# Attention units with VectorE's masking and projection steps in another order

## What was changed

On VectorE, the masking of unit u + 3 now comes before the low part of a projection that was made in unit u - 1, and no longer after it. On all three engines, the first q projection moves from unit 2 to unit 3 and the second k projection from unit 5 to unit 4; the first k stays at unit 1 and the second q at unit 6. The instructions and their number stay the same.

```diff
-        PROJ_K, PROJ_Q = {1: 0, 5: 1}, {2: 0, 6: 1}
+        PROJ_K, PROJ_Q = {1: 0, 4: 1}, {3: 0, 6: 1}
...
             def group(g, last=False):
                 for u in range(UN):
+                    over, ahead = divmod(u + 3, UN)
+                    if not (last and over):
+                        masked(g + over, ahead)
                     if not last:
                         if u - 1 in PROJ_K:
                             k_low(g + 1, PROJ_K[u - 1], PROJ_BANK)
                         if u - 1 in PROJ_Q:
                             q_strips(g + 1, PROJ_Q[u - 1], PROJ_BANK)
-                    over, ahead = divmod(u + 3, UN)
-                    if not (last and over):
-                        masked(g + over, ahead)
```

## What the kernel has to compute

```python
h = _layernorm(x, axis=-1) * (1 + ca) + sa
q = (h @ Wq.T + bq).reshape(B, N, H, D).transpose(0, 2, 1, 3)   # k and v alike
scores = jnp.einsum('bhqd,bhkd->bhqk', q, k) * SCALE
scores = jnp.where(mask[None, None], NEG_INF, scores)
attn = jax.nn.softmax(scores, axis=-1)
out = jnp.einsum('bhqk,bhkd->bhqd', attn, v)
...
x = x + ga * (out @ Wo.T + bo)
```

## Baseline

| | |
|---|---|
| median of 3 runs | 436.95 us (434.76 to 438.79) |
| profiled execution: time, span | 430.11 us, 428.3 us |
| PE busy | 375.1 us (88%) |
| DVE busy | 304.5 us (71%) |
| ACT busy | 236.0 us (55%) |
| mean granted clock of TensorE | 0.96 |

### One profiled run, no edit

One profiled execution on the slowest core, in us unless ns is written; L12 is line 12 of the kernel. 1 busy time (PEld: TensorE's weight loads), 2 busy tenths in 40 slices (PEclk: granted clock), 3 DMA queues, 4 the chain that ended last, 5 costly groups with the idle time before them and its releaser, 6 DMA issues.

```text
span 428.3 us, 8587 instructions
## 1 busy us (share of the span) xinstructions
PE 375.1 (88%) x2808; PEld 323.1 (75%) x2808; DVE 304.5 (71%) x865; ACT 236.0 (55%) x516; POOL 110.8 (26%) x124
## 2 busy tenths in 40 slices
PE   4597888998888679999989998999999999999950
PEld 4484655665566468788868888999999999999950
DVE  4958568757777697727794267788888888888830
ACT  1345468757678363355413346666666666666720
POOL 5321251000000002000026606143434343433332
PEclk9999789989899989999989999999999999999995
DMA  8410620560000196298216234442423232323262
GB/s 238 192 51 1 171 79 2 169 227 2 0 2 2 16 385 252 59 428 334 99 32 253 101 41 84 79 62 49 65 49 70 49 66 44 73 41 73 33 148 25
DMA packets 21993, 44.39 MB, mean 104 GB/s; under 512 B 5340, under 2 KB 17884, under 8 KB 20672
## 3 DMA queue, kind: packets, MB, share of 16 engines
q1 hardware_dynamic: 14720, 32.22, 21.8%
q0 software_dynamic: 6832, 11.33, 14.2%
q10 hardware_dynamic: 416, 0.53, 0.3%
HBM read 33.48 MB, written 11.63 MB: 105 GB/s over the span
## 4 chain that ended last, share of the span: by engine, by line
PE 63%; DVE 20%; issue 6%; ACT 6%; POOL 1%; DMA 1%; ACTq 1%; DVEq 0%; POOLq 0%
PE ps L630 54%; DVE p_sb L1293 4%; PE ps L799 3%; PE ps L813 2%; DVE w_lo L1608 2%; ACT w_hi L1190 2%; DVE p_t L1303 2%; DMA wmod_first<-in_wmod 1%; ACT q_sub L1049 1%; DVE act_lo L1554 1%; DVE act_f L1540 1%; PE ps L922 1%; PE ps L786 1%; POOL acc L556 1%; DVE w_lo L1532 1%
## 5 line engine op out<-in xcount | busy, mean ns | idle before, releaser
L1608 DVE TENSOR_TENSOR w_lo<-w_raw,w_hi 128x768 fp32r<-128x768 f32 x72 | 69.0, 958 | 10.8 <-ACT w_hi L1190 8.1
L556 POOL DMA_INDIRECT acc<-y_out,of_slot x23 | 36.7, 1595 | 92.9 <-DVE y_out L1621 90.5
L1190 ACT ACTIVATE w_hi<-w_raw 128x768 fp32r x72 | 60.3, 837 | 0.0
L1058 ACT ACTIVATE p_sb<-p_sb,nmax 128x256 f32<-128x256 f32 (+1 forms) x128 | 47.5, 443 | 6.4 <-DVE nmax L1299 6.2
L1188 ACT ACTIVATE r_f<-ps 128x256 f32<-128x256 f32 (+1 forms) x75 | 25.1, 334 | 46.9 <-PE ps L630 44.7
L630 PE MATMUL ps<-xt_hi,w_hi 128*128 128x256 f32 x160 | 47.6, 297 | 1.6 <-DVE xt_lo L1520 0.9
L630 PE MATMUL ps<-xt_hi,w_lo 128*128 128x256 f32 x160 | 45.2, 283 | 0.0
L630 PE MATMUL ps<-xt_lo,w_hi 128*128 128x256 f32 x160 | 45.2, 282 | 0.0
L799 PE MATMUL ps<-ident,p_sb 128*128 128x128 f32 x192 | 29.5, 294 | 14.3 <-DVE p_t L1303 12.2
L1293 DVE CUSTOM_DVE_ANT_0 p_sb<-ps,mask 128x256 f32<-128x256 f32 (+1 forms) x128 | 37.9, 352 | 2.2 <-PE ps L786 0.9
L630 PE MATMUL ps<-xt_lo_odd,w_hi 128*128 128x128 f32 x140 | 38.6, 275 | 0.0
(11 more groups left out here) (246 smaller groups left out, 1010.5 us busy)
## 6 DMA issues: line engine op xcount, KB each, us to landing
w_raw<-in_experts SPq DMA_DIRECT2D x8, 1920.0 KB, 11.8
w_raw<-in_shared SPq DMA_DIRECT2D x2, 1920.0 KB, 9.3
slots_x<-zeros SPq DMA_DIRECT2D x8, 260.0 KB, 3.1
xg<-slots_x SPq DMA_DIRECT2D x8, 256.0 KB, 2.9
x_all<-in_x SPq DMA_DIRECT2D x4, 256.0 KB, 4.4
wmod_rest<-in_wmod SPq DMA_DIRECT2D x1, 1024.0 KB, 8.0
acc<-x_all SPq DMA_DIRECT2D x4, 256.0 KB, 12.2
acc<-y_shared POOLq DMA_DIRECT2D x1, 1024.0 KB
```

Source lines behind the costliest of these rows:

```text
L556: pool.indirect_dma_start(acc[:, :], bass.IndirectOffsetOnAxis(ap=of_slot[:, block, AT_TOKEN - C:AT_TOKEN - C + 1].bitcast(i32), axis=0), ...
L1058: last = act.activation(w, w, ACT.Exp, scale=SCALE, bias=nmax[:, u % SR, 2 * qt + i:2 * qt + i + 1])
L1190: act.activation(w_hi[:, tile, :], next_weights(2, eid, tile), ACT.Copy).then_inc(s_wh, 1)
L1608: dve.tensor_tensor(w_lo[:, tile, :], next_weights(2, eid, tile), w_hi[:, tile, :].bitcast(fp32), ALU.subtract).then_inc(s_wlo, 1)
```

## Timing with the edit

Slower: a run takes 2.0% more time than it did.

The changed kernel takes 442.1 us (median of 4 runs, 437.54 to 445.36) against 435.86 us (4 runs) before: the ratio is 1.0204, with a 95% interval of 1.0133 to 1.0274. It is slower.

A forecast was written before the change was run, and what follows sets the result against it. The prediction took PE, busy 21.94 of 25 us in the first three attention groups, as the limit, with only its waiting to be won. Sum: 436.95 - 2.5 - 2 + 1.5 = 434 us, range 429.5 to 438.5 (8 in 10).

The forecast's parts named there:

- Masking first wins 0.3 us at each of twelve places: VectorE, attention groups: masking starts 1.0 us earlier, the copy to p_t 0.3 us; twelve places give 3.6 us, 2.5 counted.
- New places win 2 us by spreading the projections: First k and q projections taken apart: half of PE's waits for k's low part go, projection units not adjacent; 2 us won.
- The wait for bank 7 at unit 4: Second k projection waits until VectorE has written q's strips: 0.9 us in each of three groups, 2.7 us, 1.5 counted lost.
- The way to slower that the prediction named: PE waits fully for q's strips at unit 4, next transposes at half clock: 3 x 2 us, 442 us; over 1% slower: 0.12.

## Afterwards

### Why the prediction was wrong

434 us were forecast, with 429.5 to 438.5 as the range; 442.1 us were measured, against 435.86 us before (ratio 1.0204). Three terms made the forecast: 2.5 us won by masking first, 2 us won by the new places, 1.5 us lost to a wait for bank 7.

**The main cause.** Masking takes VectorE about 1.4 us, and it now stands ahead of the low part of a projection, for which TensorE's next projection waits: a q projection needs k's low part, and a k projection needs bank 7, the PSUM bank of all projections, free of q's strips (VectorE's part of q). With the order changed alone, in the old places, the kernel is slower by a ratio of 1.0164 (1.012 to 1.0207); TensorE's weight loads wait 9.7 us for k's low part in place of 2.0 us. With only k's low part behind the masking the ratio is 1.0312 (1.0223 to 1.04), with only q's strips behind it 0.995. In the changed kernel itself the new places keep q projections away from k's low part, and the same lateness comes out at the second k projection: it waits 5.8 us in all (1.42, 1.42 and 3.00 us) for q's strips, against 1.1 us with the new places and the old order. Of the ratio of 1.0204 the places alone bring 1.0079 and the order on top of them 1.012 (roughly 1.004 to 1.021, an estimate from the two intervals).

How much of a loss is standing still and how much is slower matmuls can be read from the traces, one for each kernel. TensorE does the same 2808 matmuls in all of them:

| kernel | span, us | TensorE busy, us | not busy, us |
|---|---|---|---|
| before | 428.3 | 375.1 | 53.2 |
| changed | 443.6 | 380.5 | 63.1 |
| order alone | 438.3 | 375.1 | 63.2 |
| places alone | 437.4 | 378.2 | 59.2 |
| only k's low part behind the masking | 442.2 | 380.0 | 62.2 |
| only q's strips behind the masking | 428.5 | 375.1 | 53.4 |

In its trace the order alone costs standing still and nothing else: 10.0 us, of which the pauses ahead of q projections are 7.7 us (8.3 against 0.6 us). In the changed kernel's trace some two thirds of the difference are standing still (9.9 of 15.3 us), and the rest is longer matmuls at a lower granted clock. That trace is the slowest of four runs, so the shares in the median run aren't known from it.

**Masking first wins 0.3 us at each of twelve places.** This step failed in what it followed. It followed VectorE's copy of the transposed weights to p_t, for which TensorE's next transposes wait. That copy comes behind both steps and gains whichever stands first. The prediction priced the delay of the low part, about 1.1 us (1.4 us of masking less the 0.3 us by which VectorE starts earlier), only at unit 4. The row that should have stopped me was there: TensorE already waited 2.0 us in six for k's low part, so nothing was to spare and every delay of that step had to appear on TensorE. With the order alone changed, TensorE's six pauses there are 1.3 to 1.5 us each, where the longest before was 0.2 us. For q's strips alone the step was right: nothing stands close behind them in the old places, and that half of the order makes the kernel about 2 us faster (430.25 against 432.48 us, ratio 0.995, 0.9905 to 0.9995).

**New places win 2 us by spreading the projections.** Wrong in sign: with the places changed alone the kernel is slower, ratio 1.0079 (1.0039 to 1.0119), although TensorE's waits for k's low part vanished from its trace, and not only half of them as forecast. The q projection at unit 2 was not a burden on a crowded unit; it filled the time in which TensorE has to wait for the copy to p_t. Without it TensorE pauses 1.9 us there in each of three groups (1.91, 1.88 and 1.89 us in the changed kernel).

**The wait for bank 7 at unit 4.** The mechanism was right, the size was off: forecast as 0.9 us in each group and then cut to 1.5 us in all, it measured 5.8 us. Cutting it because TensorE had waiting there anyway was not backed by a row. Two of the three waits are 1.42 us; in the first group VectorE's step between the masking and q's strips (128 x 4 elements) took 1.80 us in place of 0.17 us, which makes the third 3.00 us.

**The way to slower that the prediction named**, TensorE waiting in full for q's strips at unit 4 and the pause pulling its clock down, 442 us, held in its first half in all three groups and in its second half in two: behind the waits of 1.42 us the projection's matmuls took 0.63 us each, in place of 0.39 us at full clock. That it names the measured 442 us is partly luck: it left out the pause of 1.9 us in the emptied unit, and its own sum, 436.95 + 3 x 2, is 443. The clock's share of the loss stays open. Behind the pauses of 1.9 us in the changed kernel the next projection ran at a granted clock of 0.50 (1.2 GHz) in two groups and of 1.00 (2.4 GHz) in one. With the pause partly filled by three extra matmuls it ran at full clock in all three, but with the second k projection back at unit 5 it did so in two of three behind the same pause unfilled. And the time with the pause filled, ratio 1.0156 (1.0005 to 1.0306), isn't separated from the changed kernel's. The Trainium skill's page "TensorE: Matmul & The Clock Gate", section "A second HAM failure mode: psum-queue depth-cycling", describes how short idles between groups of matmuls let the clock swing between its half and its full rate. The traces here agree as far as they show such swings, behind pauses of 0.84 to 2.0 us, but the same pause was followed by half clock in one group and by full clock in another.

### What to carry to other kernels

When two steps of one engine change places, ask of each who waits for its result next and how long that one waits now; the step whose reader already waits goes first, even if its input comes later and the engine stands idle for it. Ask it for each kind of step by itself: here k's low part belongs ahead of the masking and q's strips behind it, and only the two together hid that one half was a small gain. And before work is moved away from a crowded place, see what that engine will do there instead: a projection that seems to crowd a unit may be filling a wait.

### What was not expected of the hardware

A pause of TensorE of under 1 us can be followed by half clock: in the kernel before, transposes behind a wait of 0.84 us took 1.47 to 1.51 us in place of 0.85 us, in each of the three groups and not once, as the prediction had it. It doesn't always come: with k's low part first and q's strips behind the masking, the transposes behind a pause of 0.84 or 0.85 us ran at full clock in all three groups, as this row of the third shows.

```profile
116.76 0.85 PE L799 MATMUL ps<-ident,p_sb 128*128 128x128 f32 x6 [0.84 <-DVE p_t L1303]
```

So the granted clock adds a part to such pauses that a sum of waits doesn't hold; with the places changed alone it was 0.90, 0.80 and 0.81 over the three groups, where the kernel before had 0.85, 0.94 and 0.93.

A tiny step of VectorE can be held up while GpSimd works on large tiles. The row maxima's scaling took 1.80 us once, in the changed kernel's first group, while GpSimd ran a tensor_tensor over 128 x 1024 elements; in the other groups it took 0.17 us. It ended 0.02 us after GpSimd's operation. In six other kernels here, that of before among them, it also began while that operation ran, took 0.24 to 1.85 us, and ended 0.02 to 0.03 us behind it each time; the masking steps beside it kept their 0.42 us. With the order alone changed (1.85 us) the transposes behind it waited 2.49 us, and 0.84 and 0.85 us in the other two groups. That the one holds up the other is read from these times alone, no run was made for it.

```profile
60.37 2.35 POOL L515 TENSOR_TENSOR y_gated<-ga_b,bo_b 128x1024 f32<-128x1024 f32 x1 [10.92 <-DMA cb_b<-rows_dram]
...
60.94 1.80 DVE L1299 TENSOR_SCALAR nmax<-rmax 128x4 f32<-128x4 f32 x1
```
